# A two-layer MetaFormer block: the row scan's sum moved to TensorE, one gated product moved to Pool, four weight casts moved from DMA to ScalarE, two VectorE steps reordered

## The chip, the cores and the metric

The kernel runs on one core of a Trainium2 chip. The metric is the device time of one execution in microseconds. Before the change it is 145.12 us, the median of three runs (145.07 to 145.24).

## The reference

The input has 512 tokens (2 images of 16 x 16) with 128 channels. Four steps follow each other, each with a normalisation in front and added to its input:

```
x = x + neighbourhood_attention(ln(x))          # 8 heads, 7x7 window
t = t + moe(ln(t), 8 experts, hidden 256, relu, top 2)
x = x + gated_complex_scan(ln(x))               # the "conv" step
t = t + moe(ln(t), 8 experts, hidden 512, gelu, top 2)
```

The conv step is where most of the change lies:

```
lam = sigmoid(x @ Wl + bl);  gr, gi = lam*cos(theta), lam*sin(theta)
ir, ii = (1 - lam) * silu(x @ Wi + bi), split into two parts
h1 = complex scan of (ir, ii) with (gr, gi) along the first axis
h2 = the same scan along the second axis
feat = concat(real(h1 + h2), imag(h1 + h2));  gate = silu(x @ Wg + bg)
out = (layer_norm(feat) * ln_g + ln_b) * gate @ Wo + bo
```

The token array is read as an axis of length 2 and one of length 16 for the scans, so the scan along the first axis has only two steps: its second half is the input plus a turned, damped copy of its first half.

## The kernel before, in words

All products that need accuracy are made of three float32r products: high part by high part, low part of the weights by high part, high part by low part. A weight therefore exists as a high part (`w_hi`) and a low part (`w_lo`). There are 12 units of 1024 columns: units 0 to 3 belong to the first mixture, units 4 to 11 to the second. The high parts of units 0 to 3 are made by ScalarE (`split_high`, L450 to L453), those of units 4 to 11 by eight converting DMAs on Pool's queue (L331, L332) beside the eight plain loads of the same data on SP's queue. All low parts are made by Pool (`split_low`, L342 to L350), units 7 to 11 of them at the beginning of the second mixture (L423).

Each engine has its program written out by hand, with semaphores between them. The stages follow one another: attention (up to about 38 us), first mixture (39 to 66), conv (66 to 92), second mixture (93 to the end).

**Start.** TensorE runs products of zeros ahead of the first work (L928: nine of 512 columns, L929: two of 256), then turns the four normalised tiles (`turn_rows`, L913 to L921), then starts the attention products.

**Mixtures.** The 16 or 32 hidden chunks go through TensorE (`hidden`, L1091; `expert_out`, L1105), ScalarE (L537, L538) and VectorE (`low_part`, L760). VectorE also spreads the gates (`weights_out`, L769 to L775, a shuffle) and multiplies each expert's output by its gate (`weigh`, L777 to L785); Pool adds the results (`accumulate`, L366 to L380). The order on VectorE is that of L794 to L806: for expert e, the low parts of the chunks of e + 1, then `weigh(e)`, then `weights_out(e + 1)`. For expert 6 `weigh` is made in two halves. At the end TensorE turns Pool's sum and the last expert's term into the token layout (L1139, called from L1142 to L1150) and VectorE adds them to the input (L809).

**Conv.** VectorE makes the two scans and the sums around them (L821 to L857). The row scan's second half lies on Pool (L411 to L413, in tile Q0); VectorE adds it to banks 1 and 2 of PSUM (L845), and L849 and L853 add the banks to the column scan's real and imaginary part, which gives S_R and S_I. VectorE then makes both gated products (L857: T1 from S_R, T2 from S_I), the statistics (L861, L865), and joins the parts (L871, L876). TensorE in the same time: the residual with its bias into bank 3 (L1173), gate by `wo_gain` into bank 4 (`through_wo`, L1163 to L1168), gate by `wo_bias` into bank 3 (L1180, L1181), the turned S_R and S_I (L1186), the two gated products through `wo_gain` into bank 0, and then 28 products whose result nobody reads (`keep_warm`, L901, with their record at L905: ten at L1195, eight at L1197, two times five at L1200), after which `turn_rows(3)` and the second mixture begin. L876 needs bank 3 complete. ScalarE has nothing between its table load for the square root (L575) and the deviation (L577).

## Time and profile before

| | |
|---|---|
| median of three runs | 145.12 us |
| the profiled execution, whole | 145.48 us |
| its span from the first to the last instruction | 143.7 us |
| TensorE busy | 130.9 us (91%) |
| VectorE busy | 111.1 us (77%) |
| ScalarE busy | 100.0 us (70%) |
| Pool busy | 69.5 us (48%) |
| granted TensorE clock, all stretches | 1.00 |
| DMA | 12.25 MB, busy up to 37.5 us |
| engine waits that a DMA ended | 2.0 us for x, 1.5 us for the columns, 0.5 us for the attention weights, all before 5.7 us |

A line of the timeline gives the start in us from the span's start, the length, the engine (PE is TensorE, DVE VectorE, ACT ScalarE), the line of the kernel, what is written and read, how many instructions are merged, and in brackets how long the engine stood idle before and what released it. A line without a bracket followed its predecessor at once. Records of matmuls overlap, so the distance of two starts is what one costs in a row, not the length. A float32 matmul appears as two records.

### The profile page before, as it was taken

What the parts mean: (1) busy time and instruction counts of PE and PEld (TensorE: products, weight loads), DVE (VectorE), ACT (ScalarE), POOL (GpSimd) and SP (SyncE); (2) the same over time, 40 slices, a digit from 0 to 9 for tenths busy, and PEclk for the clock granted to TensorE, in tenths of its full rate; (3) what the DMA queues carried; (4) which work ended last, traced back from release to release, by engine and by line L of the source; (5) the groups of instructions that cost most, each with busy time, mean ns of one, the idle gap of its engine ahead of it and who ended that gap; (6) DMA issues with size and microseconds to landing.
All of it is one profiled execution on the core that took longest, in us unless ns stands there. A gap on an engine that the chain in (4) does not pass through costs nothing. (4 is left out here: it accounts for less than half of the span.)

```text
span 143.7 us, 2345 instructions
## 1 busy us (share of the span) xinstructions
PE 130.9 (91%) x786; PEld 104.4 (73%) x786; DVE 111.1 (77%) x308; ACT 100.0 (70%) x179; POOL 69.5 (48%) x65
## 2 busy tenths in 40 slices
PE   5999989899999999977955789999999999999982
PEld 4855757678788888847734779887888888888871
DVE  1774799568869999997499999779978578577572
ACT  3497737687499999912796501669999889898800
POOL 7295597019105697560289633001999723033030
PEclk9999999999999999999999999999999999999999
DMA  4899999996000000000000000000000000000002
GB/s 107 174 318 407 406 409 405 403 408 260 14 0 5 0 0 0 0 0 2 5 0 2 0 0 0 0 5 0 0 0 0 2 0 0 7 0 0 0 0 73
DMA packets 4858, 12.25 MB, mean 85 GB/s; under 512 B 730, under 2 KB 2010, under 8 KB 4846
## 3 DMA queue, kind: packets, MB, share of 16 engines
q1 hardware_dynamic: 3694, 7.91, 16.2%
q0 software_dynamic: 1152, 4.19, 7.8%
q8 instruction: 6, 0.10, 0.3%
q14 instruction: 6, 0.05, 0.1%
HBM read 11.84 MB, written 0.26 MB: 84 GB/s over the span
## 5 line engine op out<-in xcount | busy, mean ns | idle before, releaser
L349 POOL TENSOR_TENSOR w_lo<-w_raw,w_hi 128x1024 fp32r<-128x1024 f32 x12 | 28.5, 2399 | 32.4 <-DVE comb_parts L755 20.6
L537 ACT ACTIVATE h_hi<-ps,col 128x512 fp32r<-128x512 f32 x48 | 34.5, 719 | 5.3 <-PE ps L1103 1.9
L538 ACT ACTIVATE ps<-ps,col 128x512 f32<-128x512 f32 x48 | 33.1, 689 | 0.0
L765 DVE TENSOR_TENSOR h_lo<-ps,h_hi 128x512 fp32r<-128x512 f32 x48 | 30.8, 681 | 1.1 <-ACT ps L538 0.5
L380 POOL TENSOR_TENSOR acc<-acc,term 128x512 f32<-128x512 f32 x10 | 13.0, 1296 | 16.1 <-DVE term L784 15.7
L784 DVE SCALAR_TENSOR_TENSOR term<-ps,col,weight_b 128x512 f32<-128x512 f32 (+1 forms) x20 | 12.5, 640 | 9.6 <-PE ps L891 9.4
L891 PE MATMUL ps<-h_lo,w_hi 128*128 128x512 f32 x48 | 19.1, 399 | 0.6 <-DVE h_lo L765 0.6
L887 PE MATMUL ps<-h_hi,w_hi 128*128 128x512 f32 x48 | 19.1, 397 | 0.0
L1099 PE MATMUL ps<-x_hi,w_hi 128*128 128x512 f32 x48 | 19.0, 397 | 0.0
L1103 PE MATMUL ps<-x_lo,w_hi 128*128 128x512 f32 x48 | 19.0, 395 | 0.0
L1100 PE MATMUL ps<-x_hi,w_lo 128*128 128x512 f32 x48 | 18.7, 389 | 0.0
L888 PE MATMUL ps<-h_hi,w_lo 128*128 128x512 f32 x48 | 18.7, 389 | 0.0
L905 PE MATMUL ps<-attn_hi 128*128 128x384 f32 x62 | 13.2, 352 | 0.0
L891 PEld LDWEIGHTS ps<-h_lo,w_hi 128*128 128x128 f32 x48 | 9.0, 188 | 3.8 <-DVE h_lo L765 1.8
L775 DVE STREAM_SHUFFLE weight_b<-ps 128x512 f32<-128x512 f32 x16 | 11.7, 743 | 0.0
L905 PEld LDWEIGHTS ps<-attn_hi 128*128 128x128 f32 x62 | 10.9, 193 | 0.0
L435 ACT ACT_TABLE_LOAD x8 | 10.3, 1283 | 0.8 <-PEq L1258 0.7
L1103 PEld LDWEIGHTS ps<-x_lo,w_hi 128*128 128x128 f32 x48 | 9.0, 188 | 2.0
L888 PEld LDWEIGHTS ps<-h_hi,w_lo 128*128 128x128 f32 x48 | 9.0, 188 | 1.9
L1100 PEld LDWEIGHTS ps<-x_hi,w_lo 128*128 128x128 f32 x48 | 9.0, 188 | 1.9
L441 ACT ACTIVATE std<-mean_var,col 128x2 f32<-128x2 f32 x8 | 2.4, 296 | 11.5 <-DVE mean_var L603 11.5
L1099 PEld LDWEIGHTS ps<-x_hi,w_hi 128*128 128x128 f32 x48 | 9.0, 188 | 1.7
(192 smaller groups left out, 243.9 us busy)
## 6 DMA issues: line engine op xcount, KB each, us to landing
w_raw<-in_ffn_w SPq DMA_DIRECT2D x12, 512.0 KB, 17.5
w_hi<-in_ffn_w POOLq DMA_DIRECT2D x8, 512.0 KB, 15.2
conv_raw<-in_conv_w SPq DMA_DIRECT2D x1, 448.0 KB, 12.6
attn_raw<-in_attn_w SPq DMA_DIRECT2D x1, 320.0 KB, 3.4
x_tok<-in_x SPq DMA_DIRECT2D x1, 256.0 KB, 2.6
out<-x_tok SPq DMA_DIRECT2D x2, 128.0 KB, 1.8
row<-in_rows SPq DMA_DIRECT2D x1, 140.0 KB, 3.8
ident<-in_identity SPq DMA_DIRECT2D x1, 64.0 KB, 2.7
```

Source lines behind the costliest of these rows:

```text
L349: nc.gpsimd.tensor_tensor(w_lo[:, u, :], w_raw[:, u, :], w_hi[:, u, :].bitcast(F32), ALU.subtract).then_inc(w_lo_ready, 1)
L380: nc.gpsimd.tensor_tensor(acc[:, :], acc[:, :], term[:, e % 2, :], ALU.add).then_inc(f["acc_step"], 1)
L537: nc.scalar.activation(h_hi[:, n % H_SLOTS, :], bank, func, bias=bias).then_inc(f["h_ready"], 1)
L538: nc.scalar.activation(bank, bank, func, bias=bias).then_inc(f["h_whole"], 1)
L765: nc.vector.tensor_tensor(h_lo[:, n % H_SLOTS, :], ps[:, H_BANKS[n % H_RING], :], h_hi[:, n % H_SLOTS, :].bitcast(F32), ALU.subtract).then ...
L887: nc.tensor.matmul(out, w_h, m_h, start=start, stop=False, skip_group_check=shared)
L888: nc.tensor.matmul(out, w_l, m_h, start=False, stop=False, skip_group_check=shared)
L891: return nc.tensor.matmul(out, w_h, m_l, start=False, stop=stop, skip_group_check=shared)
L905: nc.tensor.matmul(ps[:, bank, 0:3 * C], attn_hi[:, 0:C], attn_hi[:, 0:3 * C], start=True, stop=True)
L1099: nc.tensor.matmul(out, w_hi[:, u, at], x_hi[:, :], start=True, stop=False)
L1100: nc.tensor.matmul(out, w_lo[:, u, at], x_hi[:, :], start=False, stop=False)
L1103: nc.tensor.matmul(out, w_hi[:, u, at], x_lo[:, :], start=False, stop=True).then_inc(f["h_in_psum"], 1)
```

## The change

Five things are changed.

1. The two short products of zeros at the start (L929) are gone.
2. Only units 4 to 7 of `w_hi` are loaded by converting DMAs. Units 8 to 11 are copied by ScalarE from `w_raw` in the conv stage, between the table load and the deviation; Pool's `split_low` waits for these copies.
3. In the conv stage the row scan's sum is made by TensorE. It first writes IN_R and IN_I into banks 1 and 2 with identity products, later adds the two halves of Q0 with two identity products of 256 columns; VectorE's add L845 is gone. The product T1 is made by Pool, T2 stays on VectorE. `split_low(6)` on Pool waits for T2.
4. The gate by `wo_bias` products go behind the gated products; L876 waits for them (`residual_in_psum`). The first group of ten `keep_warm` products becomes five.
5. In the first mixture the low part of the last chunk goes behind `weigh(6)`. In the second mixture `weights_out(e + 1)` goes ahead of `weigh(e)`.

New semaphores are left out of the diff.

```diff
--- before.py
+++ after.py
@@ -67,6 +67,7 @@
 H_AHEAD = 4
 UNITS = 12
 CAST_FROM = 4
+COPY_FROM = 8
 QUADRANT = 32
 
 
...
@@ -182,7 +183,7 @@
             "ld_x", "ld_attn", "ld_cols", "ld_masks", "ld_id", "ld_rows"))
         ld_small, ld_conv = sem("ld_small"), sem("ld_conv")
         ld_w = [sem(f"ld_w{u}") for u in range(12)]
-        ld_cast = [sem(f"ld_cast{u}") for u in range(CAST_FROM, 12)]
+        ld_cast = [sem(f"ld_cast{u}") for u in range(CAST_FROM, COPY_FROM)]
         stored = sem("stored")
         dve_step = sem("dve_step")
         pool_step = sem("pool_step")
@@ -328,7 +330,7 @@
                 pool.wait_ge(norm_ready, TILES)
                 nc.gpsimd.tensor_tensor(attn_lo[:, :], attn_raw[:, 0:QKV], attn_hi[:, :].bitcast(F32),
                                         ALU.subtract).then_inc(attn_lo_ready, 1)
-                for u in range(CAST_FROM, UNITS):
+                for u in range(CAST_FROM, COPY_FROM):
                     nc.gpsimd.dma_start(w_hi[:, u, :], ffn1_w[:, 1024 * (u - 4):1024 * (u - 3)]).then_inc(ld_cast[u - CAST_FROM], 16)
 
                 pool.wait_ge(ld_rows, 16)
@@ -341,8 +343,8 @@
 
                 def split_low(u):
 
-                    if u < CAST_FROM:
-                        pool.wait_ge(w_hi_ready, u + 1)
+                    if u < CAST_FROM or u >= COPY_FROM:
+                        pool.wait_ge(w_hi_ready, (u if u < CAST_FROM else u - COPY_FROM + CAST_FROM) + 1)
                     else:
                         pool.wait_ge(ld_w[u], 16)
                         pool.wait_ge(ld_cast[u - CAST_FROM], 16)
@@ -416,7 +418,10 @@
                 pool.wait_ge(state_copied, 1)
                 nc.gpsimd.tensor_tensor(awb(VI_S), abw(V_I), along_w(rot_s), ALU.mult).then_inc(turned_by_pool, 1)
                 nc.gpsimd.tensor_tensor(awb(VI_C), abw(V_I), along_w(rot_c), ALU.mult).then_inc(turned_by_pool, 1)
-                pool.wait_ge(gated, 2)
+                pool.wait_ge(feat_ready, 1)
+                pool.wait_ge(gate_ready, 1)
+                nc.gpsimd.tensor_tensor(slot(T1), slot(S_R), slot(GATE0), ALU.mult).then_inc(gated_pool, 1)
+                pool.wait_ge(gated_dve, 1)
                 split_low(6)
 
                 pool.wait_ge(ffn[1]["comb_ready"], 1)
@@ -573,6 +578,8 @@
                 nc.scalar.activation(slot(GATES_OUT), ps[:, 4, :], ACT.Copy, scale=-1.0).then_inc(gates_ready, 1)
 
                 load_table(ACT.Sqrt)
+                for u in range(COPY_FROM, UNITS):
+                    split_high(u)
                 act.wait_ge(feat_var, 1)
                 nc.scalar.activation(std[:, :], mean_var[:, :, 1], ACT.Sqrt,
                                      bias=col[:, COL_EPS5:COL_EPS5 + 1]).then_inc(feat_std, 1)
@@ -792,14 +799,20 @@
                     weights_out(1, 1, False)
                     weigh(0, term[:, 0, :], 0)
                     for e in range(1, EXPERTS - 1):
-                        for n in range(e * chunks + 2, (e + 1) * chunks + 2):
+                        late = k == 0 and e == EXPERTS - 2
+                        for n in range(e * chunks + 2, (e + 1) * chunks + 2 - late):
                             low_part(n)
+                        if k == 1:
+                            weights_out(e + 1, (e + 1) % 2, True)
                         if e < EXPERTS - 2:
                             weigh(e, term[:, e % 2, :], e % 2, e - 1 if e >= 2 else None)
                         else:
                             for half in range(2):
                                 weigh(e, term[:, 0, pair(half)], 0, e - 1, pair(half))
-                        weights_out(e + 1, (e + 1) % 2, True)
+                        if late:
+                            low_part(EXPERTS * chunks - 1)
+                        if k == 0:
+                            weights_out(e + 1, (e + 1) % 2, True)
                     for n in range((EXPERTS - 1) * chunks + 2, EXPERTS * chunks):
                         low_part(n)
                     for half in range(2):
@@ -840,21 +853,18 @@
                 dve.wait_ge(turned_by_pool, 3)
                 dve.wait_ge(state_turned, 1)
                 nc.vector.tensor_tensor(slot(S_R), ps[:, 5, :], slot(VI_S), ALU.subtract).then_inc(state_turned, 1)
-                half = TOKENS // 2
-                dve.wait_ge(row_scan_ready, 1)
-                nc.vector.tensor_tensor(ps[:, 1:3, half:], ps[:, 1:3, half:], slot(Q0).rearrange("p (n t) -> p n t", n=2),
-                                        ALU.add).then_inc(in_added, 1)
                 dve.wait_ge(in_added, 1)
                 dve.wait_ge(state_turned, 3)
                 nc.vector.tensor_tensor(slot(S_R), ps[:, 1, :], slot(S_R), ALU.add).then_inc(feat_ready, 1)
                 dve.wait_ge(turned_by_pool, 4)
                 nc.vector.tensor_tensor(slot(S_I), ps[:, 6, :], slot(VI_C), ALU.add).then_inc(state_turned, 1)
+                dve.wait_ge(in_added, 2)
                 dve.wait_ge(state_turned, 4)
                 nc.vector.tensor_tensor(slot(S_I), ps[:, 2, :], slot(S_I), ALU.add).then_inc(feat_ready, 1)
                 dve.wait_ge(gate_ready, 2)
-                for g in range(2):
-                    dve.wait_ge(feat_ready, g + 1)
-                    nc.vector.tensor_tensor(slot((T1, T2)[g]), slot((S_R, S_I)[g]), slot(GATE0 + g), ALU.mult).then_inc(gated, 1)
+                dve.wait_ge(feat_ready, 2)
+                dve.wait_ge(turned_by_pool, 2)
+                nc.vector.tensor_tensor(slot(T2), slot(S_I), slot(GATE1), ALU.mult).then_inc(gated_dve, 1)
 
                 dve.wait_ge(feat_in_psum, 2)
                 for n in range(TILES):
@@ -872,6 +882,7 @@
                                                           ps[:, 0, tile(n)], ALU.mult, ALU.add)
                 dve.wait_ge(feat_std, 1)
                 link(nc.vector.reciprocal(rstd[:, :], std[:, :]))
+                dve.wait_ge(residual_in_psum, 1)
                 for n in range(TILES):
                     nc.vector.scalar_tensor_tensor(x_tok[:, n, :], x_norm[:, n, :], rstd[:, n:n + 1], ps[:, 3, tile(n)],
                                                    ALU.mult, ALU.add).then_inc(residual_ready, 1)
@@ -926,7 +937,6 @@
                                      skip_group_check=True)
 
                 zeros(9, TOKENS)
-                zeros(2, 2 * P)
                 pe.wait_ge(ld_id, 16)
                 turn_rows(0)
                 pe.wait_ge(ld_masks, 16)
@@ -1168,6 +1178,12 @@
                     return last
 
 
+                for n in range(2):
+                    pe.wait_ge(in_copied, n + 1)
+                    pe.wait_ge(input_turned, n + 1)
+                    nc.tensor.matmul(ps[:, 1 + n, :], ident[:, :], slot(IN_R + n), start=True, stop=False,
+                                     skip_group_check=True)
+
                 pe.wait_ge(bias_added, 2)
                 pe.wait_ge(gate_ready, 1)
                 nc.tensor.matmul(ps[:, 3, :], ident[:, :], x_bias[:, :, :].rearrange("p n c -> p (n c)"),
@@ -1177,8 +1193,11 @@
                 for g in range(2):
                     last = through_wo(4, g, slot(GATE0 + g), start=(g == 0))
                 last.then_inc(gates_in_psum, 1)
-                for g in range(2):
-                    through_wo(3, g, slot(GATE0 + g), start=False, wo=wo_bias)
+                half = TOKENS // 2
+                pe.wait_ge(row_scan_ready, 1)
+                for n in range(2):
+                    nc.tensor.matmul(ps[:, 1 + n, half:], ident[:, :], slot(Q0)[:, half * n:half * (n + 1)], start=False,
+                                     stop=True, skip_group_check=True).then_inc(in_added, 1)
 
                 for g in range(2):
                     pe.wait_ge(feat_ready, g + 1)
@@ -1187,12 +1206,15 @@
                                                    ident[:, :])
                     last.then_inc(feat_in_psum, 1)
                 for g in range(2):
-                    pe.wait_ge(gated, g + 1)
+                    pe.wait_ge((gated_pool, gated_dve)[g], 1)
                     last = through_wo(0, g, slot((T1, T2)[g]), start=(g == 0))
                 last.then_inc(wo_in_psum, 1)
-
-
-                keep_warm(10, 2)
+                for g in range(2):
+                    last = through_wo(3, g, slot(GATE0 + g), start=False, wo=wo_bias)
+                last.then_inc(residual_in_psum, 1)
+
+
+                keep_warm(5, 2)
                 pe.wait_ge(feat_var, 1)
                 keep_warm(8, 2)
                 for n in (1, 3):
```

## Rows read from the trace of the kernel before

**Rows 1.** Chain that ended last, in order of time: start us, us, what

```profile
136.48 0.73 DVE weight_b L775
...
137.82 0.50 PE ps L891
```

**Rows 2.** Timeline, VectorE, conv stage: start us, us, engine line, tiles, count [idle before]

```profile
80.95 0.69 DVE L845 TENSOR_TENSOR ps<-ps,probs 128x512 f32<-128x512 f32 x1
...
83.61 0.68 DVE L857 TENSOR_TENSOR probs<-h_full 128x512 f32<-128x512 f32 x1
...
84.81 1.42 DVE L861 BATCH_NORM_STATS2 bn<-ps 128x6 f32<-128x256 f32 x4
...
87.92 0.61 DVE L876 SCALAR_TENSOR_TENSOR x_tok<-x_norm,rstd,ps 128x128 f32<-128x128 f32 x2
```

**Rows 3.** Timeline, TensorE, conv stage

```profile
77.00 1.10 PE L1173 MATMUL ps<-x_bias,ident 128*128 128x512 f32 x2 [3.12 <-ACT h_full L567]
77.93 1.95 PE L1166 MATMUL ps<-wo_gain,h_full 128*128 128x128 f32 x16
79.71 1.95 PE L1166 MATMUL ps<-wo_bias,h_full 128*128 128x128 f32 x16
...
83.75 0.66 PE L1186 MATMUL ps<-ident,h_full 128*128 128x128 f32 x4 [0.66 <-DVE h_full L853]
...
86.15 5.11 PE L905 MATMUL ps<-attn_hi 128*128 128x384 f32 x28
91.10 0.27 PE L917 MATMUL ps<-ident,x_norm 128*128 128x128 f32 x1
...
91.92 0.27 PE L917 MATMUL ps<-ident,x_norm 128*128 128x128 f32 x1
```

**Rows 4.** Timeline, TensorE, start of the kernel

```profile
1.44 4.64 PE L911 MATMUL ps<-h_lo 128*128 128x512 f32 x11 [1.44 <-DVE h_lo L620]
5.88 0.41 PE L917 MATMUL ps<-ident,x_norm 128*128 128x128 f32 x1
...
7.39 0.60 PE L925 MATMUL ps<-probs 20*128 20x512 bf16 x2
```

**Rows 5.** Timeline, VectorE, start of the kernel

```profile
4.89 0.60 DVE L613 TENSOR_SCALAR x_norm<-x_tok,mean_var,rstd 128x128 f32<-128x128 f32 x2
```

**Rows 6.** Timeline, ScalarE, attention stage

```profile
16.05 2.00 ACT L453 ACTIVATE w_hi<-w_raw 128x1024 fp32r<-128x1024 f32 x2
```

**Rows 7.** Timeline, VectorE, end of the first mixture

```profile
61.02 1.28 DVE L765 TENSOR_TENSOR h_lo<-ps,h_hi 128x512 fp32r<-128x512 f32 x2
...
63.82 0.88 DVE L784 SCALAR_TENSOR_TENSOR term<-ps,col,weight_b 128x256 f32<-128x256 f32 x2
65.52 0.49 DVE L809 TENSOR_TENSOR x_tok<-ps,x_tok 128x128 f32<-128x128 f32 x2 [0.82 <-PE ps L1139]
```

**Rows 8.** Timelines, Pool and TensorE, end of the first mixture

```profile
62.85 1.41 POOL L377 TENSOR_TENSOR acc<-acc,term 128x256 f32<-128x256 f32 x2 [1.03 <-DVE term L784]
...
64.87 1.06 PE L1139 MATMUL ps<-ident,term 128*128 128x128 f32 x8
```

**Rows 9.** Timelines, Pool and ScalarE, conv stage

```profile
80.19 1.31 POOL L418 TENSOR_TENSOR h_full<-probs,rot_c 128x512 f32<-128x512 f32 x1
...
86.67 0.30 ACT L577 ACTIVATE std<-mean_var,col 128x4 f32<-128x4 f32 x1 [4.65 <-DVE mean_var L865]
...
92.12 0.64 ACT L448 ACTIVATE x_hi<-ps 128x256 fp32r<-128x256 f32 x2
```

**Rows 10.** Timelines, Pool and VectorE, attention stage

```profile
17.18 4.66 POOL L349 TENSOR_TENSOR w_lo<-w_raw,w_hi 128x1024 fp32r<-128x1024 f32 x2 [0.72 <-ACT w_hi L453]
...
20.77 1.09 DVE L669 SCALAR_TENSOR_TENSOR rot_c<-rot_c,rot_t 128x1 f32<-128x1 f32 x1
```

**Rows 11.** Timelines, VectorE and TensorE, end of the second mixture

```profile
135.66 0.88 DVE L784 SCALAR_TENSOR_TENSOR term<-ps,col,weight_b 128x256 f32<-128x256 f32 x2 [1.47 <-PE ps L891]
...
137.07 0.39 PE L888 MATMUL ps<-h_hi,w_lo 128*128 128x512 f32 x1
```

More of the change, by code:

```diff
@@ L214, in build @@
             sem("z_in_psum"), sem("lam_act"), sem("silu_ready"), sem("gate_ready"))
+        residual_in_psum = sem("residual_in_psum")
         in_ready, row_scan_ready = sem("in_ready"), sem("row_scan_ready")
@@ L219, in build @@
         scanned, in_added, state_turned = sem("scanned"), sem("in_added"), sem("state_turned")
-        feat_ready, feat_in_psum, gated, wo_in_psum = (
-            sem("feat_ready"), sem("feat_in_psum"), sem("gated"), sem("wo_in_psum"))
+        feat_ready, feat_in_psum, (gated_pool, gated_dve), wo_in_psum = (
+            sem("feat_ready"), sem("feat_in_psum"), (sem("gated_pool"), sem("gated_dve")), sem("wo_in_psum"))
         feat_var, feat_std, feat_stats_ready = sem("feat_var"), sem("feat_std"), sem("feat_stats_ready")
```

## The prediction

> **What bounds the kernel now.** I read the chain of waits first. It reaches back only to 136.48 us, where a VectorE shuffle (L775) stands ahead of the low part that TensorE's L891 at 137.82 waits for [rows 1]: the last expert is late by VectorE's order of work. Then I read the timelines of each engine, stage by stage, and looked for rows without a bracket. In the conv stage VectorE has none from L845 to L876 [rows 2]: it is the pace there up to L876, and every add taken off it should come out. But TensorE has no idle row either from 86.15 to 91.92 [rows 3]: behind the last gated product come 28 warming products, and the first transposition for the second mixture (91.10) begins when they are through. Two engines thus end this stage nearly together. At the start TensorE is busy from 1.44 to 5.88 with zeros before it turns the first tile [rows 4]. Between the two mixtures' ends TensorE issues without a break, so a shift of an earlier stage is kept. DMA is no bound: by the table of the profile no engine waits for one after 5.7 us.
>
> **Start: two products of zeros less.** The eleven products hold 9 x 512 + 2 x 256 = 5120 columns and go from 1.44 to 5.88, 1.15 columns per ns; the 512 removed are worth 0.43 us [rows 4]. The first tiles are normalised at 4.89 + 0.60/2, about 5.2 [rows 5], so turning may begin at 5.45. Against this stands the clock. The granted clock reads 1.00 throughout, yet 1.15 columns per ns is the 1.2 GHz level, while L925 at 7.39 takes two products of 512 columns in 0.60, tail included, which is the 2.4 GHz level [rows 4]. The rise lies shortly ahead of 7.39. If it stays where it is, the first L925 product, now at 6.96, runs partly at the lower level and some 0.1 us is given back. Ends: 0 (the rise moves back by as much as the work that is left slow) and -0.43; I take **-0.34**, nearest to the rows with the rise in place. What follows in attention hangs on these products, on VectorE's and ScalarE's answers to them and on no DMA, so it moves along.
>
> The Trainium skill (TensorE: Matmul & The Clock Gate, "What's actually happening") says that the low clock is the default and that sustained activity releases it. By that rule taking early work away speaks against the change; as TensorE here goes from zeros to real work without a gap, the rule would leave the sum as it is, and its bad case is the slower rival below.
>
> **Four converting DMAs less, four copies more.** Each copy lasts about 1 us (two take 2.00 [rows 6]), four take 3.9. They stand in ScalarE's idle stretch of 4.65 us ahead of L577 [rows 9], from 82.0 to 85.9. L577 (0.30 us) then ends by 86.3; the reciprocal that needs it comes right ahead of L876, at 87.2 in the sum below. So zero, with 0.9 us to spare; without that cover it would cost its overrun. On Pool's queue four issues go, ahead of a wait for ScalarE: zero. The plain loads stay on SP's queue and get the bandwidth that is freed: they come sooner, and nobody waits for them. Pool's low parts of units 8 to 11 are made in the second mixture, some 15 us after the copies.
>
> **End of the first mixture.** `weigh(6)` moves ahead of the last low part, whose place is 0.6 us (two take 1.28 with their overlap [rows 7]), so Pool's adds at 62.85 start 0.6 us sooner [rows 8] and end at 63.67 instead of 64.27. The last low part is 0.8 us later (two half weighs) and ends at 63.1; TensorE's last hidden product then ends near 63.65, ahead of 63.82, when the last weigh begins in either order [rows 7]. TensorE turned the sum before the term; the term starts at 64.87 [rows 8]. Now the sum is through by 64.38, and the term's first tile needs the first half of the last weigh, done at 63.82 + 0.48 = 64.30 plus a semaphore. So L1139's term part begins 0.40 to 0.50 sooner, L809 (65.52) with it. Ends: 0 if the late hidden product holds the last weigh by more than the 0.17 us of room, and -0.5. I take **-0.45**.
>
> **Conv.** VectorE: two products take 1.20 from start to start [rows 2], 0.60 for one. L845 goes: L849, L851 and L853 come 0.60 sooner. T1 goes too, but T2 must now wait for L853's end, so T2 gains 1.1. L861 waits for the turned S_I, which is bound to L853 (83.75 [rows 3]) and gains 0.60 to 83.15, done by 83.8: L861 starts near 83.85 instead of 84.81. VectorE alone would then reach L876 about 0.95 sooner.
>
> What feeds it: the copies of IN_R and IN_I lie in TensorE's idle 3.12 us ahead of L1173; such a product of 512 columns takes 0.93 (77.00 to 77.93). The two adds of 256 columns follow the gate products at 79.71 [rows 3], where the bias products were, and cost 0.93 together: the first is ready by 80.4, the second by 80.9, both ahead of their readers: L849 moves into L845's place, just after 80.95 (81.07 with its wait for L842), L853 to 82.4. T1 on Pool: L418 ends at 81.50 [rows 9], S_R is there at 81.76 (81.07 + 0.69), and one product of this size takes 1.31: done by 83.2, while TensorE needs it at 83.6, behind the four turns of S_I. Both are covered; the cover is 0.4 us for T1.
>
> TensorE's own sum decides. From the turned S_I to the first warming product were 2.40 us (83.75 to 86.15), about 0.1 of it the wait for T1, which is now ready. Then come the bias products, 1.78 (77.93 to 79.71 for as many), so they start near 85.45 and end by 87.4. L876 waits for them: 87.45 instead of 87.92, not the 86.97 that VectorE could do. Then 23 warming products instead of 28, at (91.10 - 86.15)/28 = 0.177 each. First transposition: 91.10 - 0.60 - 0.10 + 1.78 - 0.88 = 91.30; with the bias products' tail overlapped as before, 91.2. **It comes 0.1 to 0.2 later than now.** The fourth, now at 91.92 plus 0.27 [rows 3], lands near 92.3 to 92.4. ScalarE's second x_hi copy started near 92.4, held by its table load [rows 9]; that hold comes 0.5 sooner, and the transposition takes its place. The second mixture therefore starts within 0.1 us of where it did: **0**. Ends: -0.5 (L876's gain, if the warming products were no pace) and +0.3.
>
> The row of another stage shows a danger: L669, 128x1 and all in SBUF, took 1.09 us and ended at 21.86, just as Pool's two L349 (17.18 plus 4.66) ended at 21.84 [rows 10]. T2, all in SBUF, starts near 83.1, behind L853, beside Pool's T1. The Trainium skill (SBUF — State Buffer, "Who interferes with whom") says that a VectorE instruction with two SBUF inputs and a Pool instruction that reads SBUF exclude each other, whichever comes first. By the rows T2 would wait some 0.1 us for T1's end and still be ready 0.5 us before TensorE asks: nothing in the sum.
>
> **End of the second mixture.** For expert 7 the shuffle moves into VectorE's idle 1.47 us ahead of the last `weigh(6)` [rows 11], and the low part at 137.1 comes 0.64 sooner. TensorE's L888 starts at 137.07, L891 at 137.82 [rows 11, 1]: 0.75 where 512 columns at the 2.4 GHz level take 0.21, and the restarted product lasts 0.11 longer (0.50 against 0.39). With the low part ready at 137.15, L891 is held by nothing. **-0.64**, ends -0.5 and -0.66; everything behind it, the output included, moves along. For the earlier experts the shuffle sits in the same idle time: zero.
>
> **Sum.** -0.34 - 0.45 + 0 - 0.64 = -1.43 us. The profiled execution took 145.48 us with a span of 143.7 us, so 1.8 us lie around it; its span should become 142.3 and the whole 144.05. The median of the runs is 0.36 below the profiled one: 145.12 - 1.43 = **143.7 us**.
>
> **The rivals.**
> (a) Forecast, 143.7: TensorE's tail in conv eats VectorE's gain. For it: the unbroken rows from 86.15. Chance 0.50.
> (b) The conv gain comes through: the warming products end earlier than I count, and L876's 0.47 reaches the mixture. 143.2. Against it: every term of that tail is measured. 0.15.
> (c) Part of the gain is lost: the clock eats the start's 0.34, or the last weigh is held, or conv loses 0.3. 144.0 to 144.6. Each step has 0.1 to 0.4 us of room. 0.22.
> (d) The port takes the other order: Pool's T1 begins only when T2 is at work, from 83.8 to 85.1, and TensorE's products start 1.5 later: 145.2, no change. It decides if T1 starts more than 1.2 us after 81.85. Against it: Pool is free at 81.50. 0.06.
> (e) Slower: the clock rises later for want of the zeros. Attention's first products follow without idle time, and each microsecond of them at 1.2 GHz costs half a microsecond. To eat the 1.43 and 0.3 more, the rise must come 3.5 us later, near 10.7; at 5 us later the time is 146.2. Against it: TensorE stays busy from 1.44 on. 0.04.
> (f) The change doesn't do what it says: the shuffle or the last low part is held by something else, and two of the gains are missing: 144.8. 0.03.
>
> **How the numbers follow.** 0.2% (0.29 us) is about what a measurement can tell here, so the border is 144.83. Faster takes (a), (b) and (c), 0.87, and a little of (f): 0.88; same 0.07; slower 0.05. The terms' own ends add up to 143.05 and 144.6; the range from 143.1 to 144.5 takes in (a), (b) and most of (c), and leaves out (d), (e), (f) and the edge.
>
> **What would show it.** Turning begins near 5.45 instead of 5.88; L925 still shows one slow product. L809 of the first mixture comes 0.8 sooner (0.34 and 0.45). Counted from L853, the last x_hi copy has gained nothing though L876 has gained 0.5; the transpositions follow the warming products without an idle row. T1 on Pool is done before TensorE asks, and no idle row stands ahead of the first gated product. The shuffle for expert 7 is ahead of 135, and L891 has no wait. I am wrong if conv's length from its first product to the second mixture changes by over 0.3 us, if ScalarE's copies reach past L577's call, or if a stage that the change doesn't touch grows.

## The result and the profile after

The changed kernel takes 144.0 us (median of 21 runs, 143.8 to 145.59) against 145.13 us (21 runs, 144.93 to 145.64) for the kernel before: ratio 0.9924, with a 95% interval from 0.9912 to 0.9936. The forecast was 143.7. The profiled execution took 144.43 us with a span of 142.6 us, against 145.48 and 143.7. One execution of experiment 9, of 146.99 us, fell into a slower state of the chip and is left out of its counts and its ratio.

Of line numbers in the changed file: zeros L922, transpositions L928, warming products L916, identity products L1184 and L1199, output projection L1176, turned sums L1205, T1 on Pool L423, T2 L867, joining step L887 (L876 before), end of a mixture L822 (L809 before), first hidden product of a mixture L1109 (L1099 before).

The chain that ended last is read first (start, length, engine, what). Before it reached back to 136.48 only [rows 1]:

```profile
62.46 0.61 DVE h_lo L772
63.11 0.50 PE ps L902
...
82.87 0.66 PE ps L1205 x4
83.53 3.57 PE ps L1176 x32
87.10 4.00 PE ps L916 x23
...
137.97 1.35 PE ps L1149 x12
139.35 0.74 DVE x_tok L822 x3
```

The shuffle ahead of the last low part is gone from it, and it now runs through the whole conv stage into the first mixture's end. From 83.53 it is TensorE alone: 16 short products of the output projection (32 records, as they are float32), then 23 products that warm and whose results nobody reads.

The start, by TensorE's timeline, to be held against [rows 4]:

```profile
1.44 4.21 PE L922 MATMUL ps<-h_lo 128*128 128x512 f32 x9 [1.44 <-DVE h_lo L627]
5.45 0.41 PE L928 MATMUL ps<-ident,x_norm 128*128 128x128 f32 x1
...
7.13 0.84 PE L936 MATMUL ps<-probs 20*128 20x512 bf16 x2
...
8.45 0.40 PE L960 MATMUL ps<-x_hi,attn_lo 128*96 128x512 f32 x1
```

Turning begins 0.43 sooner, as forecast. But the two mask products take 0.84 here, tail included, where they took 0.60: the first runs at the lower clock level (it starts at 7.13, the second at 7.53: 512 columns in 0.40). The first product with the low attention weights starts at 8.45; before it was 8.47. Nothing is left of the gain.

The end of the first mixture and the conv stage on VectorE, beside [rows 2, 7]:

```profile
65.10 0.49 DVE L822 TENSOR_TENSOR x_tok<-ps,x_tok 128x128 f32<-128x128 f32 x2 [0.41 <-PE ps L1149]
...
80.73 0.69 DVE L858 TENSOR_TENSOR h_full<-ps,h_full 128x512 f32<-128x512 f32 x1
...
82.13 0.69 DVE L863 TENSOR_TENSOR h_full<-ps,h_full 128x512 f32<-128x512 f32 x1
82.91 0.69 DVE L867 TENSOR_TENSOR h_full<-h_full 128x512 f32<-128x512 f32 x1
83.57 1.43 DVE L871 BATCH_NORM_STATS2 bn<-ps 128x6 f32<-128x256 f32 x4
...
87.21 0.61 DVE L887 SCALAR_TENSOR_TENSOR x_tok<-x_norm,rstd,ps 128x128 f32<-128x128 f32 x2 [0.55 <-PE ps L1176]
```

L822 comes 0.42 sooner than before. L871 comes 1.24 sooner than its equal, 0.82 of it inside the stage. L887 comes only 0.71 sooner, and it has a bracket that it hadn't: VectorE now stands idle for 0.55 us until the bias products (L1176) are through. The same stage on TensorE, beside [rows 3]:

```profile
74.39 1.96 PE L1184 MATMUL ps<-probs,ident 128*128 128x512 f32 x4 [0.91 <-DVE ps L839]
76.59 1.10 PE L1189 MATMUL ps<-x_bias,ident 128*128 128x512 f32 x2 [0.25 <-ACT h_full L572]
...
79.31 1.03 PE L1199 MATMUL ps<-probs,ident 128*128 128x256 f32 x4
...
85.15 1.95 PE L1176 MATMUL ps<-wo_bias,h_full 128*128 128x128 f32 x16
86.86 4.24 PE L916 MATMUL ps<-attn_hi 128*128 128x384 f32 x23
90.94 0.27 PE L928 MATMUL ps<-ident,x_norm 128*128 128x128 f32 x1
...
92.62 0.48 PE L1109 MATMUL ps<-x_hi,w_hi 128*128 128x512 f32 x1
```

No line from 83 on has a bracket. From the mixture's L822 to the first hidden product of the next are 92.62 - 65.10 = 27.52 us; before they were 27.56 (93.08 - 65.52). Pool and ScalarE beside it, beside [rows 8, 9] (first Pool's timeline, then ScalarE's):

```profile
62.24 1.42 POOL L379 TENSOR_TENSOR acc<-acc,term 128x256 f32<-128x256 f32 x2 [0.43 <-DVE term L791]
...
81.50 1.28 POOL L423 TENSOR_TENSOR probs<-h_full 128x512 f32<-128x512 f32 x1 [0.42 <-DVE h_full L858]
```

```profile
81.53 3.88 ACT L458 ACTIVATE w_hi<-w_raw 128x1024 fp32r<-128x1024 f32 x4
85.44 0.30 ACT L584 ACTIVATE std<-mean_var,col 128x4 f32<-128x4 f32 x1
```

T1 ends at 82.78, ahead of the 83.37 at which TensorE takes it; the copies end at 85.41 and the deviation at 85.74, ahead of the reciprocal at 86.49. The end of the second mixture on VectorE, beside [rows 11]:

```profile
133.69 0.73 DVE L782 STREAM_SHUFFLE weight_b<-ps 128x512 f32<-128x512 f32 x1
135.23 0.88 DVE L791 SCALAR_TENSOR_TENSOR term<-ps,col,weight_b 128x256 f32<-128x256 f32 x2 [0.81 <-PE ps L902]
136.03 1.27 DVE L772 TENSOR_TENSOR h_lo<-ps,h_hi 128x512 fp32r<-128x512 f32 x2
```

The shuffle lies in the idle time and the last low parts follow the half weighs at once. On TensorE the hidden product after them has no bracket any more.

**Where the time went**, by distances of starts in the two profiled executions:

| stretch | before | after | difference | forecast |
|---|---|---|---|---|
| start to the first add after attention | 34.55 | 34.54 | -0.01 | -0.34 |
| to L809 / L822 of the first mixture | 30.97 | 30.56 | -0.41 | -0.45 |
| to the first hidden product of the second | 27.56 | 27.52 | -0.04 | 0 |
| to its last L809 / L822 | 47.32 | 46.73 | -0.59 | -0.64 |
| sum | | | -1.05 | -1.43 |

Three terms came to within 0.05 us; the start, 0.33 us short of its forecast in this pair of executions, is what is missing between 143.7 and 144.0.

### The profile page after: what moved, and what is told of

Its sections match the earlier page's. It is cut to its first block, busy times and chain, and to the rows that moved or that the text cites. A ratio compares the mean times of both kernels' runs of the same rounds, so it can differ in the third digit from the quotient of the medians.

```text
span 142.6 us, 2347 instructions
## 1 busy us (share of the span) xinstructions
PE 132.1 (93%) x787; PEld 104.4 (73%) x787; DVE 110.8 (78%) x306; ACT 104.0 (73%) x183; POOL 68.6 (48%) x62
## 4 chain that ended last, share of the span: by engine, by line
PE 42%; DVE 10%; ACT 1%; issue 1%; DVEq 0%
PE ps L902 6%; PE ps L898 5%; PE ps L1109 5%; PE ps L899 5%; PE ps L1113 5%; PE ps L1110 5%; PE ps L916 4%; PE ps L1176 3%; PE ps L1149 2%; DVE x_tok L822 1%; DVE ps L849 1%; DVE ps L846 1%; DVE x_norm L620 1%; PE ps L928 1%; DVE bn L607 1%
## 5 line engine op out<-in xcount | busy, mean ns | idle before, releaser
L772 DVE TENSOR_TENSOR h_lo<-ps,h_hi 128x512 fp32r<-128x512 f32 x48 | 31.4, 685 | 3.9 <-ACT ps L543 3.6
L1109 PE MATMUL ps<-x_hi,w_hi 128*128 128x512 f32 x48 | 19.1, 397 | 0.0
L916 PE MATMUL ps<-attn_hi 128*128 128x384 f32 x57 | 12.3, 353 | 0.0
L1109 PEld LDWEIGHTS ps<-x_hi,w_hi 128*128 128x128 f32 x48 | 9.0, 188 | 1.7
L898 PEld LDWEIGHTS ps<-h_hi,w_hi 128*128 128x128 f32 x48 | 9.0, 188 | 1.7
```

The source lines that it names most:

```text
L772: nc.vector.tensor_tensor(h_lo[:, n % H_SLOTS, :], ps[:, H_BANKS[n % H_RING], :], h_hi[:, n % H_SLOTS, :].bitcast(F32), ALU.subtract).then ...
L898: nc.tensor.matmul(out, w_h, m_h, start=start, stop=False, skip_group_check=shared)
L916: nc.tensor.matmul(ps[:, bank, 0:3 * C], attn_hi[:, 0:C], attn_hi[:, 0:3 * C], start=True, stop=True)
L1109: nc.tensor.matmul(out, w_hi[:, u, at], x_hi[:, :], start=True, stop=False)
```

## The experiments

**1. The zeros alone, taken out of the kernel before.**

```diff
                 zeros(9, TOKENS)
-                zeros(2, 2 * P)
```

> The kernel before without the two products of zeros of 256 columns at the start, nothing else. Theory A (the rise of TensorE's clock comes later by what the removed work would have filled, so the first product of 512 columns behind the transpositions takes 0.40 us instead of 0.23): the first transposition begins near 5.45 instead of 5.88, but L944's successor starts within 0.1 us of the kernel before, and the time is 145.1, ratio 0.999 to 1.001. Rival B (the late rise in the one profile of the changed kernel was chance; the start's gain is real and another stage lost it): 144.75 to 144.85, ratio near 0.9977.

144.99 us (11 runs) against 145.11: ratio 0.9989, interval 0.9976 to 1.0001. The middle is half the forecast term; the interval alone reaches from no gain to the whole 0.34. The profile shows neither theory's start: its clock was up before the transpositions, and something else held the low-weight product (below, under 3).

**2. The zeros put back into the changed kernel.**

```diff
                 zeros(9, TOKENS)
+                zeros(2, 2 * P)
```

> The changed kernel with the two products of zeros put back. Theory A: the time of the changed kernel, 144.0, ratio to the kernel before near 0.9925, and the clock's rise ahead of the first product of 512 columns. Rival B: 0.3 us slower than the changed kernel, 144.3, ratio near 0.9947.

143.93 us (5 runs): ratio 0.9916, 0.9894 to 0.9937. A term of 0.34 would give 144.34, 0.9947, which lies outside. For the changed kernel the forecast gain is thereby excluded; no gain at all is seen in these five runs.

**3. Two more of them in the kernel before.**

```diff
-                zeros(2, 2 * P)
+                zeros(4, 2 * P)
```

> The kernel before with four products of zeros of 256 columns at the start where it has two. Theory A (two floors: the first low-weight product starts at the later of the low weights' arrival and the clock's rise, and the zeros fit under these floors, two more do not): the end moves later by 0.2 to 0.43 us (two more at the slow pitch), 145.35 to 145.55, ratio 1.0015 to 1.003. Rival B: the zeros lie beside other work whatever their number, or warm the clock earlier by as much as they take: no change, 145.1, ratio within 0.999 to 1.001.

145.27 us (12 runs): ratio 1.0011, 0.9998 to 1.0024. As a whole that lies between the two theories. Among the executions with a mean granted clock of 0.985 to 0.988, eleven of this version have a median of 145.26 and eleven of the kernel before 145.01: 0.25 us for two more, the lower part of Theory A's 0.2 to 0.43. The same choice in experiment 1 gives 144.92 (nine) against 145.06 (sixteen), 0.14 for two fewer, which is not clear of their scatter. Both choices were made after the result.

The profiled execution was the fastest of the twelve (144.94) and has the first transposition at 5.59, 0.29 before that of the kernel with two zeros: the pace of the zeros themselves differed between the executions. So I laid the starts of the profiled executions side by side (starts in us, read from the timelines; the distance of the two mask products shows the clock's level, 0.22 or 0.23 at the full level, 0.34 to 0.40 at the lower):

| execution | short zeros | first transposition | mask products | first low-weight product | first add after attention |
|---|---|---|---|---|---|
| before | 2 | 5.88 | 7.39, 7.62 | 8.47 | 34.55 |
| experiment 4 | 2 | 5.87 | 7.39, 7.62 | 8.47 | 34.55 |
| after | 0 | 5.45 | 7.13, 7.53 | 8.45 | 34.54 |
| experiment 9 | 0 | 5.54 | 7.26, 7.60 | 8.46 | 34.54 |
| experiment 11 | 0 | 5.67 | 7.17, 7.40 | 8.25 | 34.35 |
| experiment 12 | 0 | 5.46 | 6.86, 7.08 | 7.93 | 34.06 |
| experiment 2 | 2 | 5.72 | 6.76, 6.98 | 7.84 | 33.95 |
| experiment 3 | 4 | 5.59 | 6.78, 7.00 | 7.86 | 33.98 |
| experiment 6 | 0 | 5.49 | 6.80, 7.03 | 7.88 | 33.98 |
| experiment 1 | 0 | 5.45 | 6.77, 6.99 | 8.12 | 34.29 |

In the upper four the transpositions still run at the lower level (0.31 to 0.35 from the first to the second); without the zeros they come 0.3 to 0.4 sooner, but the mask products run at the lower level too, and the low-weight product starts at the same 8.46: no gain. In experiment 11 the level changed between the fourth transposition (6.70) and the first mask product, as it did in the kernel before (6.88 and 7.39); there all rows are 0.2 sooner than in the kernel before, and the first add too. In experiment 12 it changed among the transpositions. In the lower four the transpositions already run at the full level (0.17 to 0.20 apart), with no gain to be seen; the profiles of experiments 5, 7, 8 and 10 are of this kind too (first add at 33.99 to 34.16). This is TensorE's timeline of experiment 6:

```profile
1.44 4.10 PE L922 MATMUL ps<-h_lo 128*128 128x512 f32 x9 [1.44 <-DVE h_lo L627]
5.49 0.30 PE L928 MATMUL ps<-ident,x_norm 128*128 128x128 f32 x1
...
6.37 0.33 PE L928 MATMUL ps<-ident,x_norm 128*128 128x128 f32 x1
...
6.80 0.60 PE L936 MATMUL ps<-probs 20*128 20x512 bf16 x2
...
7.88 0.40 PE L960 MATMUL ps<-x_hi,attn_lo 128*96 128x512 f32 x1
```

There the fourth transposition waits for the fourth normalised tile, which VectorE finishes at 6.32; the low-weight product follows 1.56 later, and in experiments 2 and 3 (6.27 and 6.29) it is 1.57 later. Those tiles wait for the DMA that brings x; in the changed kernel's own start VectorE has this row:

```profile
3.30 0.49 DVE L607 BATCH_NORM_STATS2 bn<-x_tok 128x6 f32<-128x128 f32 x2 [1.92 <-DMA x_tok<-in_x]
```

In experiment 1 it was the attention weights that came last: Pool ended their low part at 8.06, and the product started at 8.12. From the low-weight product to the first add after attention are 26.08 to 26.17 us in all ten. So the start is set by the later of the clock's rise and of what the DMAs feed, and in most of these executions the zeros lie under one of the two. How much of them shows in the time depends on where the rise falls: nothing in the pair before and after, 0.2 us in experiment 11, which is one execution.

**4. The end of the first mixture alone, in the kernel before.**

```diff
+                        late = k == 0 and e == EXPERTS - 2
-                        for n in range(e * chunks + 2, (e + 1) * chunks + 2):
+                        for n in range(e * chunks + 2, (e + 1) * chunks + 2 - late):
                             low_part(n)
...
+                        if late:
+                            low_part(EXPERTS * chunks - 1)
```

> The kernel before with the reordering at the end of the first mixture alone (last low part behind the weigh of expert 6). Theory A: L809 of the first mixture starts near 65.1 instead of 65.52, the whole is 0.4 us faster, 144.7, ratio near 0.9972, and all of it is kept to the end. Rival C (the conv stage's warming products swallow it): 145.1, no change.

144.75 us (12 runs): ratio 0.9982, 0.9960 to 1.0005. The interval is too wide for 0.4 us, as three of the twelve executions, with a mean clock of 0.976, took 145.6 to 145.9; the seven at 0.985 to 0.988 have a median of 144.64, against 145.06 for the sixteen of the kernel before at that clock. Why three were late was not followed. The trace has the term directly:

```profile
65.13 0.49 DVE L812 TENSOR_TENSOR x_tok<-ps,x_tok 128x128 f32<-128x128 f32 x2 [0.41 <-PE ps L1142]
```

The start was that of the kernel before to the hundredth (34.55), and this row is 0.39 sooner. The gain stays: the last work of VectorE ends 0.3 sooner than before.

**5. The end of the second mixture alone, in the kernel before.**

```diff
+                        if k == 1:
+                            weights_out(e + 1, (e + 1) % 2, True)
                         if e < EXPERTS - 2:
                             weigh(e, term[:, e % 2, :], e % 2, e - 1 if e >= 2 else None)
...
-                        weights_out(e + 1, (e + 1) % 2, True)
+                        if k == 0:
+                            weights_out(e + 1, (e + 1) % 2, True)
```

> The kernel before with the reordering in the second mixture alone (the shuffle of the next expert's gates ahead of the weigh). Theory A: TensorE's wait of 0.37 us ahead of L891 near 137.8 is gone and the whole is 0.65 us faster, 144.5, ratio near 0.9955. Rival (the shuffle ahead of the weigh delays the weigh of some expert, and half of it is lost): 144.8.

144.4 us (5 runs): ratio 0.9945, 0.9923 to 0.9967, that is -0.7 us. In the profile the second mixture, from its first hidden product to the last add, takes 46.72 (92.62 to 139.34), 0.60 less than before. The term stands by itself.

**6. Eight converting transfers in the changed kernel, no copies on ScalarE.**

```diff
-COPY_FROM = 8
+COPY_FROM = 12
```

> The changed kernel with all eight converting transfers of the low weight halves left to the DMAs, and none copied by ScalarE. Theory A (the term of 0 for this part: neither the transfers nor the four copies lie on the path): same time as the changed kernel, 143.8 to 144.15 us, ratio about 0.9924. Rival B: the fewer transfers were a gain in themselves (less traffic beside the first half), so that putting them back costs 0.2 us or more, ratio 0.994 or above. Rival C: ScalarE's 3.9 us of copies delay its work in the convolution stage, so that taking them out gains 0.2 us or more, ratio 0.991 or below.

143.94 us (6 runs): ratio 0.9918, 0.9901 to 0.9935, and 27.55 us of conv stage against 27.52. (The transfers bring the high parts; the expectation calls them low.) Both the transfers and the copies cost nothing while the clock is up; experiment 10 shows what they cost when it is not.

**7. The first five of the 23 warming products taken out of the changed kernel.**

```diff
-                keep_warm(5, 2)
                 pe.wait_ge(feat_var, 1)
```

> The changed kernel without the first group of five warming products behind the bias products (18 are left). Theory A (in conv TensorE's tail of bias and warming products sets when the second mixture begins): the first transposition comes up to 0.87 us sooner, then VectorE's last normalised tile and ScalarE's table load decide, and the whole is 0.25 us faster than the changed kernel: 143.75, ratio to the kernel before near 0.9907. Rival (the gelu table load and the deviation ahead of it set the beginning): 144.0, ratio 0.9924, no change to the changed kernel.

143.73 us (6 runs): ratio 0.9895, 0.9874 to 0.9916. TensorE's timeline:

```profile
86.32 3.37 PE L916 MATMUL ps<-attn_hi 128*128 128x384 f32 x18
89.61 0.33 PE L928 MATMUL ps<-ident,x_norm 128*128 128x128 f32 x1
...
91.83 0.48 PE L1109 MATMUL ps<-x_hi,w_hi 128*128 128x512 f32 x1
```

The stage is 27.27 us long (from 64.56), 0.25 less. So the tail of TensorE was the pace, but only for these 0.25: counted from the end of the mixture the first transposition comes 0.79 sooner, and then ScalarE holds the rest. Its high parts of the turned tiles follow its table load at once:

```profile
89.47 1.28 ACT L440 ACT_TABLE_LOAD   x1
...
90.88 0.64 ACT L453 ACTIVATE x_hi<-ps 128x256 fp32r<-128x256 f32 x2
```

That load comes behind VectorE's joining step, which still waits 0.55 us for the bias products.

**8. T1 back on VectorE in the changed kernel.**

```diff
-                nc.gpsimd.tensor_tensor(slot(T1), slot(S_R), slot(GATE0), ALU.mult).then_inc(gated_pool, 1)
...
+                nc.vector.tensor_tensor(slot(T1), slot(S_R), slot(GATE0), ALU.mult).then_inc(gated_pool, 1)
                 dve.wait_ge(feat_ready, 2)
```

> The changed kernel with the product T1 back on VectorE ahead of T2; Pool has no product. Theory A (TensorE needs T1 near 83.4 and VectorE could give it at 83.47): 0.1 to 0.2 us slower than the changed kernel, 144.15, ratio to the kernel before near 0.9935, the statistics on VectorE 0.36 later but hidden behind the bias products. Rival D (Pool's product costs as much as it saves): 144.0, ratio 0.9924.

145.1 us (12 runs): ratio 0.9977, 0.9943 to 1.0012; the times fall into two groups of six, 144.08 to 144.49 and 145.71 to 146.14. The first group has a mean granted clock of 1.000, each of the second 0.988. The profiled execution is of the second; its busy times by windows (busy us and count of PE, PEld, DVE, ACT, POOL, then granted clock, DMA share, GB/s):

```profile
80.00:83.60 3.60, 1.74 (x12) 1.32 (x13) 3.39 (x7) 3.59 (x5) 0.74 (x1) 1.00 0.00 0
83.60:87.00 3.40, 3.40 (x19) 3.40 (x18) 2.16 (x11) 1.75 (x3) 2.36 (x1) 0.50 0.00 0
```

TensorE was idle for half of the first window and at half its clock all through the second, in the middle of the output projection: 19 matmul records where the changed kernel has 33 in the same window. So the group at full clock (median 144.29) says that T1's place is worth about 0.3 us there, more than the 0.1 to 0.2 expected; the other 1.6 us are the clock. The changed kernel has nearly the same idle half (1.72 busy of 3.60 in that window) and was at full clock in its profile; one of its 21 runs, the 145.59, has a mean clock of 0.988.

**9. The row scan's sum back on VectorE, no identity products.**

```diff
-                for n in range(2):
...
-                    nc.tensor.matmul(ps[:, 1 + n, :], ident[:, :], slot(IN_R + n), start=True, stop=False,
-                                     skip_group_check=True)
...
-                for n in range(2):
-                    nc.tensor.matmul(ps[:, 1 + n, half:], ident[:, :], slot(Q0)[:, half * n:half * (n + 1)], start=False,
-                                     stop=True, skip_group_check=True).then_inc(in_added, 1)
...
+                nc.vector.tensor_tensor(ps[:, 1:3, half:], ps[:, 1:3, half:], slot(Q0).rearrange("p (n t) -> p n t", n=2),
+                                        ALU.add).then_inc(in_added, 1)
```

> The changed kernel with the row scan's sum back on VectorE, and without the four identity products on TensorE. Theory A (from the sum of S_I on, TensorE's tail hangs on VectorE's chain, so an add of 0.6 us in that chain is paid in full): 144.6, ratio to the kernel before near 0.9965, everything behind the add 0.55 to 0.6 later. Rival (TensorE's tail has slack for it): 144.0 to 144.2.

144.62 us (11 runs): ratio 0.9970, 0.9947 to 0.9994. The median is Theory A's. But four of the eleven take 145.36 to 145.74, and not one execution reads a full clock (0.976 to 0.988). The identity products had a second use that I had not seen: without them TensorE is idle for 3.11 us ahead of the residual, and here the clock falls (profiled execution, windows as above):

```profile
73.00:75.80 2.80, 0.49 (x3) 0.05 (x1) 2.70 (x5) 2.73 (x7) 2.21 (x3) 1.00 0.00 0
75.80:79.00 3.20, 2.40 (x5) 1.40 (x6) 3.13 (x4) 1.72 (x4) 2.96 (x3) 0.50 0.04 8
79.00:82.60 3.60, 3.60 (x18) 3.34 (x17) 3.54 (x6) 0.50 (x1) 2.65 (x3) 0.50 0.00 0
```

VectorE's timeline shows where it hurts:

```profile
88.22 0.18 DVE L887 RECIPROCAL rstd<-std 128x4 f32<-128x4 f32 x1 [1.17 <-ACT std L584]
```

The gate products end late, so ScalarE's gate copy and table load come late, the four weight copies stand behind them (84.12 to 88.01), and the deviation behind those. This is the overrun that I named as the price of the copies without their cover. The profiled execution is one of the four late ones; what parts them from the other seven, whose clock reads as low, no profile of this version shows.

**10. The same with eight converting transfers, so that ScalarE copies nothing.**

```diff
-COPY_FROM = 8
+COPY_FROM = 12
```

> The version with the row scan's sum back on VectorE and no identity products, with all eight converting transfers besides, so that ScalarE copies no weights in the convolution stage. In the profiled execution of the version with the sum back on VectorE, TensorE ran at half its clock from 75.8 to 82.6, its gate products ended late, ScalarE's four copies began at 84.1 where they begin at 81.5 in the changed kernel, and VectorE waited 1.17 us for the deviation behind them. Theory A (the copies are what makes a low clock there expensive): executions of 145.3 and more, five of twelve before, become rare, at most one of twelve; the median falls by 0.1 to 0.3 to 144.35 to 144.55; in a profiled execution with a low stretch no wait of over 0.3 us stands ahead of VectorE's reciprocal. Rival B (the low clock is expensive by TensorE's own tail): the spread stays as it was, median 144.6 and several executions over 145.3.

144.42 us (6 runs, all between 144.34 and 144.61): ratio 0.9948, 0.9932 to 0.9963. The clock is as low as before (0.976 to 0.988), the late executions are gone, and in the profile the reciprocal has no bracket. This is Theory A's side, but weakly: with four of eleven late, six in a row without a late one come by chance about once in fifteen times. Its profiled low stretch is also shorter, and the 0.976 execution (144.61) is one only.

**11. The bias products moved into TensorE's idle time, behind the row scan's adds.**

```diff
+                for g in range(2):
+                    last = through_wo(3, g, slot(GATE0 + g), start=False, wo=wo_bias)
+                last.then_inc(residual_in_psum, 1)
...
                 last.then_inc(wo_in_psum, 1)
-                for g in range(2):
-                    last = through_wo(3, g, slot(GATE0 + g), start=False, wo=wo_bias)
-                last.then_inc(residual_in_psum, 1)
```

> The changed kernel with the bias products back in TensorE's idle time behind the row scan's sum, the rest as changed. Theory A (TensorE's tail swallowed what VectorE gained): the tail is 1.78 us shorter, L887 starts 0.5 sooner as VectorE sets it again, the transpositions wait for VectorE, and the second mixture begins 0.6 to 0.8 sooner: 143.25 to 143.4, ratio to the kernel before near 0.9875. Rival (the bias products delay the turned S_R and S_I, or the table load sets the beginning): 143.9 to 144.1.

143.45 us (6 runs): ratio 0.9873, 0.9853 to 0.9893. TensorE's timeline:

```profile
80.00 1.95 PE L1176 MATMUL ps<-wo_bias,h_full 128*128 128x128 f32 x16
...
84.89 4.33 PE L916 MATMUL ps<-attn_hi 128*128 128x384 f32 x23
89.46 0.33 PE L928 MATMUL ps<-ident,x_norm 128*128 128x128 f32 x1 [0.24 <-DVE x_norm L620]
...
91.68 0.48 PE L1109 MATMUL ps<-x_hi,w_hi 128*128 128x512 f32 x1
```

The stage is 26.78 us long (from 64.90), 0.74 less than in the changed kernel. Now TensorE has a bracket ahead of the transposition, which waits for VectorE's normalisation as it did not before. But ScalarE's high parts follow its table load at once here too (90.62 plus 0.20, then 90.73), so the transposition alone does not set the beginning of the mixture. All six executions read 0.998 or more.

**12. Besides that, ScalarE splits the first tiles ahead of its table load.**

```diff
+                high_rows(3)
                 load_table(ACT.Gelu)
-                high_rows(3)
```

> The changed kernel with the bias products ahead (as in the run that did only that, 143.45 us), and besides that ScalarE splits the first tile's high rows before it loads its next function's table, where it did so after it. Theory A: the first products of the next stage wait for that split alone once the tail of the output projection is short, so that the table load lies on the path: 0.2 to 0.3 us faster than that run, about 143.2, ratio about 0.986. Rival B: warming products or VectorE's part of the same tile end later than the split, nothing gained: 143.45, ratio 0.9873. Rival C: the table load, moved behind the split, holds up ScalarE's first work of the next stage by as much, nothing gained or a loss of up to 0.3 us.

142.98 us (4 runs): ratio 0.9855, 0.9833 to 0.9876. ScalarE's timeline:

```profile
89.83 0.39 ACT L453 ACTIVATE x_hi<-ps 128x256 fp32r<-128x256 f32 x1 [0.81 <-PE ps L928]
90.54 0.39 ACT L453 ACTIVATE x_hi<-ps 128x256 fp32r<-128x256 f32 x1 [0.33 <-PE ps L928]
90.94 1.28 ACT L440 ACT_TABLE_LOAD   x1
```

The stage is 26.59 us, 0.19 shorter than in experiment 11, at the lower edge of what I expected, and ScalarE's high parts now wait for the transposition; the rest of the 0.47 between the two medians lies in the start (34.06 against 34.35 in the profiles), which neither edit touches, and the two intervals overlap. This version beats both kernels, by 2.15 and 1.0 us.

## Why the prediction was right, and which step of it was wrong

**Start: wrong.** The step said -0.34, with the clock's rise staying where it was and "on no DMA". In the profiled pair it is -0.01: the first mask product came at 7.13 instead of 6.96, the whole of it at the lower level (0.40), and the low-weight product at 8.45 against 8.47. Experiment 2 excludes 0.34 for the changed kernel; experiments 1 and 3 and the profile of experiment 11 leave room for 0.1 to 0.2 in the mean, so that 0 isn't shown either. I reckoned from one execution, in which the clock rose shortly ahead of 7.39. In those in which it is up before the transpositions, the zeros are through before the last tile is normalised or the low weights are made, and the DMAs ahead of these set the start; in the changed kernel's own profile and that of experiment 9 the work brought forward runs at the lower level. The end of 0 that I wrote beside the term was the better value. The lost 0.33 is the miss of the sum. It is the first part of rival (c), whose range begins at the measured 144.0: (a) held for conv, and (c) came true for the start.

The rule cited there from the Trainium skill (TensorE: Matmul & The Clock Gate, "What's actually happening"), that the low clock is the default, comes with another: the number of products that one kernel runs at the low clock differs from run to run. The table agrees: the mask products ran at either level, in different executions. Whether taking zeros away moves the rise isn't shown; among the profiles are executions of both kinds with and without them.

**First mixture: right.** L379 starts 0.61 sooner, L1149's term part 0.52 (forecast 0.40 to 0.50), and L822 takes 0.41 of it. Experiment 4 gives 0.39 for this edit alone.

**Second mixture: right.** 0.59 in the trace, 0.60 in that of experiment 5, which has this edit alone. The earlier shuffles cost nothing.

**Casts to copies: right at full clock.** 0 in experiment 6. The cover of 0.9 us ahead of the reciprocal measured 0.75 (85.74 to 86.49). That this cover hangs on the clock was not in my text; experiments 9 and 10 showed it.

**Conv: right, by the mechanism it gave.** Counted from L822's new place (0.42 earlier), the forecast times 81.07, 82.4, 83.85, 85.45 and 87.45 (S_R, S_I, statistics, bias products, joining step) came at 81.15, 82.55, 83.99, 85.57 and 87.63, and the first transposition at 91.36 against 91.30. The fourth came at 92.05, sooner than the 92.3 to 92.4 forecast, and the first hidden product at 93.04 against 93.08 before. VectorE gained 0.82 and handed 0.55 of it to a wait for the bias products; the warming products took the rest. Experiments 7 and 11 show that this tail is the cause: shortened by five products it gives back 0.25, without the bias products 0.74. Close behind it stands ScalarE's table load, which took the rest of the 0.79 in experiment 7 and gave back 0.19 when it was moved in experiment 12. Rival (b), 143.2, was thereby excluded for this order of work, and (d) too: T1 was ready 0.59 before it was taken.

The port rule of the Trainium skill (SBUF — State Buffer, "Who interferes with whom") was to hold T2 until T1's end, by some 0.1 us. T1 ended at 82.78 and T2 started at 82.91, 0.09 behind S_I's end; the rows agree with the rule but would look the same without it, and no run here parts the two.

Rival (e), slower by a later rise, didn't happen; the clock's real threat was a fall in conv, which no rival of mine named. The chance of 0.88 for faster went the right way, and the likeliest time was 0.3 us too low, by the start. The upper end that I gave for the sum is wrong: the terms' own ends (0, 0, +0.3 and -0.5) add up to 144.9, not to 144.6.

## What to carry to other kernels

Where two engines end a stage together, work moved from one to the other is worth nothing until the second one's tail is cut; look for what in that tail could run in an idle stretch earlier, as the bias products did here (0.74 us of the stage). A term at the very start of a kernel shouldn't be reckoned from one execution: ask what else arrives at the same moment (a transfer, the clock) and count the gain against the latest of them. And when copies are put into an engine's idle time, write down what fixes the beginning of that time: here it was TensorE's clock.

## What the runs showed of the hardware that was not expected

The kernel before runs mostly with a fall of the clock. In the runs beside experiments 1, 2, 4 and 5, 16 of its 23 executions read a mean granted clock of 0.985 to 0.988 and took 144.87 to 145.19 us, and the five that read 1.000 took 145.46 to 145.65: a lower clock went with a shorter time. The profile of experiment 5, with the same conv stage as the kernel before, shows how (windows as above):

```profile
73.00:76.60 3.60, 0.48 (x3) 0.09 (x1) 3.50 (x5) 3.53 (x8) 2.85 (x4) 1.00 0.01 2
76.60:80.00 3.40, 3.40 (x10) 2.37 (x11) 3.33 (x6) 0.86 (x2) 3.32 (x4) 0.50 0.00 0
```

After 3.1 us without a product TensorE runs at half its clock from 76.6 to 80.0, on gate products that VectorE doesn't wait for until later: the conv stage takes 27.57 us, against 27.56 in the profile of before. In the same execution the clock had risen early and the start was 0.46 shorter (34.09). The profiled execution of before, at 1.000, was thus one of its longer ones, which is most of the 0.36 us that lay between it and the median. In the changed kernel 20 of 21 executions read 0.998 or more: its identity products begin at 74.39 in what was an idle stretch up to 77.00, and without them, in experiments 9 and 10, no execution reads more than 0.988. What decides whether the clock falls behind the idle half of 80.00 to 83.60 stays open: by the mean clock it fell in one of 21 executions of the changed kernel, in none of the 17 of experiments 2, 6 and 7, and in six of twelve of experiment 8, whose TensorE is as idle there.
